# Routing beside attention: VectorE's slots and weights in the step behind the places, the scatters one step later

**Profile.** One profiled execution on the slowest core, in us unless ns is written; L12 is line 12 of the kernel. 1 busy time (PEld: TensorE's weight loads), 2 busy tenths in 40 slices (PEclk: granted clock), 3 DMA queues, 4 the chain that ended last, 5 costly groups with the idle time before them and its releaser, 6 DMA issues. The chain is left out here.

```text
span 2210.3 us, 59748 instructions
## 1 busy us (share of the span) xinstructions
PE 2054.5 (93%) x16112; PEld 1527.0 (69%) x16112; DVE 1785.9 (81%) x5918; ACT 1559.9 (71%) x3951; POOL 1060.8 (48%) x2184
## 2 busy tenths in 40 slices
PE   7999999997999999999999999999999993999990
PEld 5666666665676766776676676676677663999990
DVE  7899999994788888888888888888888884677765
ACT  3565656565788877878787887787887872777764
POOL 5777777775223334344334334333434434444444
PEclk8999999999999999999999999999999996999995
DMA  2000000000000000000000000000200001222217
GB/s 76 23 23 27 21 28 21 28 21 15 13 2 9 4 11 11 2 12 11 3 10 11 7 6 11 9 4 11 88 2 11 11 3 39 66 65 63 67 57 228
DMA packets 63632, 62.84 MB, mean 28 GB/s; under 512 B 9834, under 2 KB 58613, under 8 KB 62855
## 3 DMA queue, kind: packets, MB, share of 16 engines
q1 hardware_dynamic: 54906, 42.64, 6.4%
q0 software_dynamic: 8448, 16.93, 2.2%
HBM read 33.17 MB, written 22.69 MB: 25 GB/s over the span
## 5 line engine op out<-in xcount | busy, mean ns | idle before, releaser
L1367 DVE SCALAR_TENSOR_TENSOR restT<-ps_t,leadT 128x512 f16<-128x512 f32 (+1 forms) x768 | 458.8, 597 | 135.1 <-ACT leadT L1294 97.7
L1294 ACT ACTIVATE leadT<-ps_t 128x512 f16<-128x512 f32 (+1 forms) x768 | 402.8, 525 | 131.8 <-PE ps_t L1168 131.7
L1151 PE MATMUL ps_s<-xT_all,qm 128*128 128x512 f32 (+1 forms) x1024 | 490.0, 560 | 0.8 <-ACT qm L1275 0.8
L1168 PEld LDWEIGHTS ps_t<-ident,p 128*128 128x128 f32 x2560 | 314.8, 141 | 238.7 <-issue 171.5
L1168 PE MATMUL ps_t<-ident,p 128*128 128x128 f32 x2560 | 415.2, 276 | 9.3 <-DVE restT L1367 5.8
L1285 ACT ACTIVATE p<-ps_s,neg_max 128x512 f32<-128x512 f32 (+1 forms) x512 | 326.1, 637 | 88.3 <-DVE neg_max L1357 74.2
L987 POOL CAST v_parts<-v_all 128x36 bf16<-128x36 f32 x256 | 57.4, 224 | 614.5 <-PE ps_o L1182 614.3
L1357 DVE CUSTOM_DVE_ANT_0 ps_s<-ps_s,mask 128x512 f32<-128x512 f32 (+1 forms) x512 | 319.8, 625 | 38.5 <-PE ps_s L1151 37.4
L1151 PEld LDWEIGHTS ps_low<-xT_all,qm 128*128 128x128 f32 x1024 | 194.6, 190 | 135.4 <-issue 122.2
L1142 PE MATMUL ps_qm<-xT_all,m_all 128*128 128x512 f32 x512 | 263.7, 597 | 3.2 <-PEq L765 3.2
L274 POOL TENSOR_TENSOR pv_prod<-probs,kv 128x2048 f32<-128x2048 f32 x64 | 259.5, 4076 | 3.8 <-POOL probs L266 2.3
(11 more groups left out here) (231 smaller groups left out, 4161.2 us busy)
## 6 DMA issues: line engine op xcount, KB each, us to landing
row_in<-rows_dram SPq DMA_DIRECT2D x136, 65.0 KB
y<-results SPq DMA_DIRECT2D x16, 512.0 KB, 5.3
xT<-in_xT SPq DMA_DIRECT2D x32, 128.0 KB, 2.1
xres<-in_xT SPq DMA_DIRECT2D x32, 128.0 KB, 2.1
xT_all<-x2T SPq DMA_DIRECT2D x32, 128.0 KB, 2.0
out_x<-x SPq DMA_DIRECT2D x16, 256.0 KB, 3.5
xT_all<-in_wide SPq DMA_DIRECT2D x1, 2760.0 KB
results<-row_out,row_in POOLq DMA_INDIRECT x136
```

Source lines behind the costliest of these rows:

```text
L1151: mm = pe.matmul(ps_s[n], qm[j][:, n * P:(n + 1) * P], xT_all[:, bass.ds(b * S, (n + 1) * P)], start=True, stop=True)
L1168: mm = pe.transpose(ps_t[g][:, at + n * P:at + (n + 1) * P], probs[i][:, n * P:(n + 1) * P], ident[:, :])
L1294: act.activation(leadT[j][g][:, :], ps_t[g][:, 0:width[g]], ACT.Copy, scale=RAISE)\
L1367: dve.scalar_tensor_tensor(out=restT[j][g][:, :], in0=ps_t[g][:, 0:width[g]], scalar=RAISE, in1=leadT[j][g][:, :], op0=ALU.mult, op1=ALU.s ...
```

**Starting point.**

| | us |
|---|---|
| median of 3 executions | 2204.5 (2201.29 to 2204.99) |
| the profiled execution | 2212.01, its span 2210.3 |
| TensorE busy | 2054.5 (93%) |
| VectorE busy | 1785.9 (81%) |
| ScalarE busy | 1559.9 (71%) |
| GpSimd busy | 1060.8 (48%) |

**Reference program.**

```python
# second layer, attention (16 heads, causal), then layernorm, then:
d2 = sum(xs * xs) + sum(centroid * centroid) - 2.0 * (xs @ centroid.T)
dist = jnp.sqrt(jnp.maximum(d2, 1e-12))
w, sel = jax.lax.top_k(dist, 2)
w = softmax(w, axis=1)
we = zeros((T, 8)).at[arange(T)[:, None], sel].add(w)
for e in range(8):
    h = silu(xs @ Wg[e] + bg[e]) * (xs @ W1[e] + b1[e])
    out = out + we[:, e:e + 1] * (h @ W2[e] + b2[e])
```

**Modification.** For all batches but the last two (`late = 1`), VectorE's slot reduction, slot cast and weight reciprocal, in a function `keep_slots` and in `first_weights`, are issued at h = 14 and no longer at h = 13; `place`, `base` and `masked` stay at h = 13. GpSimd's second weights and its scatters go one step later, to h = 15 to 18. For the last two batches nothing moves.

```diff
 # GpSimd, route(g, h)
-                    if h == 14:
+                    late = 0 if g >= NG - 2 else 1
+                    if h == 14 + late:
                         second_weights(g)
                     at_once = 4 if g == NG - 2 else 2
-                    if 14 <= h < 14 + 2 * B // at_once:
-                        scatter(g, range(at_once * (h - 14), at_once * (h - 13)))
+                    if 14 + late <= h < 14 + late + 2 * B // at_once:
+                        scatter(g, range(at_once * (h - 14 - late), at_once * (h - 13 - late)))
...
 # VectorE, find_places(g)
                                       picked[:, :].rearrange("p (r n) -> p r n", r=2), ALU.mult)\
                        .then_inc(place_step, 1)
+
+                def keep_slots(g):
                     dve.wait_ge(place_step, PLACE * g + 3)
                     dve.tensor_reduce(slot[:, :], by_tile(masked, E), AX_X, ALU.add).then_inc(place_step, 1)
                     dve.wait_ge(place_step, PLACE * (g + 1))
...
 # VectorE, route(g, h)
+                    late = 0 if g >= NG - 2 else 1
                     if h == 13:
                         find_places(g)
+                    if h == 13 + late:
+                        keep_slots(g)
                         first_weights(g)
```

**Outcome.** New time over old: 0.996, so close to no change.

The changed kernel takes 2193.51 us (median of 5 executions, 2193.09 to 2197.94), the kernel before 2204.99 us (median of 5, 2201.29 to 2205.77). The ratio is 0.996, with a 95% interval of 0.9949 to 0.9971: faster by 6.4 to 11.2 us. The profiled execution after took 2197.94 us, that of before 2212.01 us, which is longer than all 32 timed executions of the kernel before in this study (at most 2206.41 us). The experiments show that a good part of this excess stands in that one trace alone.

The account below looks back on a forecast made before the run. TensorE was taken to work almost without a gap in attention, losing time only where VectorE comes late. 14 batches x 0.44 us gave 6.2 us, lowered to 5.5: 2199 us forecast, range 2194.5 to 2204.

Parts of the forecast that it names:

- the place of the loss: Attention stage: the change acts only where VectorE comes late, the step with six routing instructions and the one behind it.
- The room ahead of restT: Before the next step's restT: VectorE's block of 1.18 us against 0.51 us of idle time, so late by about 0.67 us.
- The loss of the block: Two attention steps of 5.00 and 4.98 us, together 0.58 us over two plain steps of 4.70 us.
- What the split leaves: Parts of 0.56 and 0.62 us stick out by 0.05 and 0.11 us; 0.14 of 0.58 us stays, 0.44 us saved per batch.
- a sum of 6.2: Attention stage: 14 moved batches times 0.44 us saved gives 6.2 us.
- a step with less room: VectorE's second part meets a step that may have less room than the one shown; the gain is lowered to 5.5 us.
- two parts that each delay two steps again: Rival in the attention steps: gain halves to 3 us, time 2201.5 us; chance of within 0.2% is 0.37.
- The scatters: GpSimd's scatters moved to steps of place 15 to 18, priced at nothing because a step with scatters is plain in length.
- The forecast way to a slower time: Last scatters meet the next batch's attention-output turning and bias: 0.6 us lost in each of 14 batches, about 2210 us; chance 0.05.

**Why the prediction had the direction and mechanism right and the size too small.**

**The main cause.** Six short routing instructions of VectorE in one block at the tail of an attention step, 1.17 to 1.58 us from their start to its next restT, made that restT late, and TensorE's transposes and ScalarE's exponentials with it. Put in two parts behind two steps, they fit nearly into time in which VectorE waited. The attention stage falls from 1261.9 us (mean of two further profiles of the kernel before) to 1254.1 us, 7.8 us. With the block whole but one step later, the stage was 1261.7 us; with VectorE's instructions split and GpSimd untouched, it was 1253.6 us. So the gain is the split of the block, not its place in h and not the scatters.

**The direction and the time.** Faster was forecast, at 2199 us with 2194.5 to 2204 as range; 2193.51 us was measured, 11.5 us less than before where 5.5 were forecast, and 1.0 us below the low end. The direction and the place of the loss held; the size didn't, and the median fell outside the range. That it fell outside is in part chance: two of the five executions after, 2197.56 and 2197.94 us, lie inside.

**The room ahead of restT: the step that was mis-sized.** The prediction set the block's 1.18 us against 0.51 us in which VectorE stood idle in the step before, and called the block late by 0.67 us. The two lengths don't start at the same point. The block's start, 701.30, is also the start of VectorE's last read of a maximum, which takes 0.14 us, and the 0.51 us begin only behind such a read (kernel before, first profile):

```profile
696.43 0.14 DVE L1357 DVE_READ_ACCUMULATOR2_ANT neg_max<- 128x1 f32 x1
701.30 0.14 DVE L1357 DVE_READ_ACCUMULATOR2_ANT neg_max<- 128x1 f32 x1
```

Counted from 696.43, that step's restT at 697.07 comes 0.64 us later. Over all batches the loss is what exceeds 0.60 us from the start of a piece to restT, within 0.01 us in 13 of 14 batches of that trace: 1.18 us cost 0.58, 1.23 us cost 0.63 to 0.64, 1.58 us cost 0.99. In the one left over, 1.23 us cost 0.86. Against 0.60 us the prediction's own parts of 0.56 and 0.62 us would have left 0.02 and not 0.14.

**The loss of the block.** The prediction took it as 0.58 us, from one batch, and this batch has the shortest block of the 14. Their mean, over both steps, is 0.39 + 0.28 = 0.67 us. That this is also the figure by which the prediction called the block late is chance: in the batch that it read, the loss was 0.58.

**What the split leaves.** 0.14 us was forecast, by proportion to what sticks out over 0.51 us of idle time. In the batch that the prediction read, 0.01 us is left: the parts reach restT 0.47 and 0.61 us behind their starts. In most others the second takes 0.67 us and leaves 0.08, and the first leaves nothing; the mean is 0.09 us, nearly all in the step behind the slots (4.80 us at h = 15). A batch takes 79.34 us in the two further profiles of the kernel before and 78.77 us after, so the gain is 0.57 us and not 0.44: 14 x 0.57 = 8.0 us against a sum of 6.2. The prediction then took off 0.7 us more for a step with less room, and that room was there. It had also allowed for two parts that each delay two steps again; the first part delays none.

**The scatters.** They were priced at nothing, and that held: with GpSimd's part alone the kernel took 2203.0 us, a ratio of 0.9998 (0.9989 to 1.0007). The forecast way to a slower time, a collision of the last scatters with the next batch's bias, didn't happen: the step at h = 2 is 4.70 us after the change.

**What the rest of the 11.5 us is.** The first trace of before makes it look as if the change also removed 0.30 us a batch at h = 2, a bias instruction that held up VectorE's normalisation. It didn't: two more executions of the kernel before have no such overlap, and moving the bias alone gave 2204.2 us, ratio 0.9998. What is left is which executions the medians fell on. The first layer takes between 551 and 555 us in the profiled executions, and both of these in two executions of the same kernel before (550.97 and 554.81 us). Without it, profiled executions with a whole block and with a split one differ by 7.5 us in the mean, which lies inside the measured interval of 6.4 to 11.2 us. The timed executions fit this: after, three took 2193.1 to 2193.5 us and two 2197.6 to 2197.9, so that the median is one of the short ones, while before, four of five took 2204.5 to 2205.8 and one 2201.3. Over all timed executions of this study the fastest of each kernel differ by 6.9 us, the slowest by 8.5. Thus about 7 to 8 us are the change's. That the remaining 4 us are the first layer's spread is inferred, as the timed executions have no trace, and what makes its length vary wasn't tried.

**A fault of method.** An excess of 0.3 us at another step could have been seen in the trace of before. Had the prediction counted it as a gain, it would have come nearer to 2193.5 us for a wrong reason: 8.0 + 4.2 = 12.2 us. One profiled execution isn't the kernel.

**What to carry to other kernels.**

A block of small instructions on an engine that nearly keeps pace costs only what exceeds the room ahead of its next needed instruction. Here that room was 0.60 us from the start of the block to restT: a block of 1.23 us cost 0.63 us, and parts of 0.47 and 0.67 us together cost 0.08. Find this room in the timeline of the steps, counting it and the block from the same point; then cut side work into parts that fit it, and take its loss as a mean over all repetitions. Before an effect that a single trace shows is credited to a change, profile the unchanged kernel a second time.

**What the runs showed of the hardware.**

A GpSimd instruction can hold up a VectorE instruction that shares no data with it. In one profiled execution of the kernel before, GpSimd's addition of the bias (two inputs, 128x512, 1.04 us) was running when VectorE's normalisation began, and the latter, usually 0.18 us, took 0.63 to 0.89 us in 14 batches and ended 0.04 to 0.05 us behind GpSimd's instruction each time; the step at h = 2 was 0.19 to 0.45 us longer. In two further executions of the same kernel the bias ended before it and all normalisations took 0.17 to 0.19 us. The Trainium skill has this rule, in "SBUF — State Buffer", section "Who interferes with whom": a VectorE instruction with two SBUF inputs contends with a GpSimd instruction that reads SBUF, and the order of issue decides which of the two blocks. The trace agrees for this pair: both inputs of the normalisation are in SBUF, and it ended with GpSimd's instruction, which had begun first.

Another overlap of the same kind cost nothing. In 15 batches of every trace the normalisation begins 1.20 to 1.41 us into GpSimd's power instruction, which also has two inputs in SBUF but only 8 elements in each partition, and it takes 0.18 us in all of them (kernel before, first profile):

```profile
688.40 1.65 POOL L1036 TENSOR_TENSOR r_dist<-r_top,r_half 128x8 f32<-128x8 f32 x1
689.60 0.18 DVE L1393 TENSOR_TENSOR sa<-out_sum,recip 128x32 f32<-128x32 f32 x1
```

So an overlap in time doesn't by itself hold up VectorE; here the measurement decides, and why the two cases differ wasn't tried.

GpSimd's gap behind a pair of indirect DMAs isn't fixed: 0.44 us in one execution and 0.78 us in another of the same kernel, at the same place. The first layer took between 551.0 and 554.9 us with the same instructions.
